# Statistics loads of x inside a phase: both halves issued by SyncE

### What does this kernel compute?

```python
x = x + _L0_conv_ref(_gn(x), ...)    # group norm (32 groups), masked 3x3 convolution
x = x + _L1_conv_ref(_gn(x), ...)    # group norm, then:
    x1, x2 = x[:, :16], x[:, 16:]
    x1 = _dwconv(x1, w_1xk, ...)     # 31 taps along the rows
    x1 = _dwconv(x1, w_kx1, ...)     # 31 taps along the columns
    out = gelu(einsum('bchw,oc->bohw', concatenate((x1, x2)), w1) + b1)
```

### What was edited?

Inside a phase, ScalarE no longer issues the load of the second half of a statistics chunk; SyncE issues it right behind its load of the first half. The wait, the buffers, the bytes and the semaphore counts are as before.

```diff
@@ SyncE, phase
                     if stats and j + ahead + 1 < CH:
-                        load_stats(sp, m + 1, j + ahead + 1, (0,))
+                        load_stats(sp, m + 1, j + ahead + 1, both)
@@ ScalarE, phase
                         load_x(act, m + 1, j + 6 - CH, (1,))
-                    ahead = SB if mix else SA0
-                    if stats and j + ahead + 1 < CH:
-                        load_stats(act, m + 1, j + ahead + 1, (1,))
                     if mix:
                         if j % DG == 0 and j // DG + 2 < CH // DG:
                             load_d(j // DG + 2)
                         if j + 1 < CH:
                             gelu(j + 1)
```

### What does the profiler show before the change?

One profiled execution on the slowest core, in us unless ns is written; L12 is line 12 of the kernel. 1 busy time (PEld: TensorE's weight loads), 2 busy tenths in 40 slices (PEclk: granted clock), 3 DMA queues, 4 the chain that ended last, 5 costly groups with the idle time before them and its releaser, 6 DMA issues.

```text
span 4854.2 us, 150897 instructions
## 1 busy us (share of the span) xinstructions
PE 3650.7 (75%) x60162; PEld 2654.7 (55%) x60162; DVE 3142.7 (65%) x4937; ACT 2184.3 (45%) x2845; POOL 17.7 (0%) x36
## 2 busy tenths in 40 slices
PE   2877868778687786877868678687686867868896
PEld 1664655546455564654646546455464554646662
DVE  6856757567575675756757567575575756758583
ACT  1334545445454454534545435454454543545555
POOL 0000000000000000000000000000000000000000
PEclk9988988889898898988989889898898988989896
DMA  9767777777777777777777777777777777777667
GB/s 212 188 162 171 185 191 180 192 172 183 186 181 191 172 186 190 182 185 170 192 187 183 192 167 194 181 183 195 167 199 172 187 195 168 206 170 184 171 175 206
DMA packets 414676, 892.64 MB, mean 184 GB/s; under 512 B 85316, under 2 KB 209348, under 8 KB 410308
## 3 DMA queue, kind: packets, MB, share of 16 engines
q1 hardware_dynamic: 234260, 522.44, 43.5%
q10 hardware_dynamic: 179632, 359.62, 29.2%
HBM read 569.77 MB, written 311.95 MB: 182 GB/s over the span
## 4 chain that ended last, share of the span: by engine, by line
issue 90%; DMA 3%; PE 3%; ACTq 1%; DVE 1%; SPq 1%; ACT 1%; POOL 0%; POOLq 0%; DVEq 0%
DMA x<-s_x_split 2%; PE ps L552 1%; DMA gt<-in_x 1%; ACTq L399 1%; PE ps L644 1%; PE ps L646 0%; PE ps L574 0%; DVE st L681 0%; SPq L238 0%; DMA s_dw_out<-dwt 0%; DMA x<-s_dw_out 0%; ACT gt L416 0%; POOL v L336 0%; ACTq L390 0%; DMA zt<-s_x_split 0%
## 5 line engine op out<-in xcount | busy, mean ns | idle before, releaser
L552 PE MATMUL ps<-zh,wt 64*64 64x448 f16 (+1 forms) x34560 | 1994.8, 360 | 84.8 <-issue 48.0
L552 PEld LDWEIGHTS ps<-zh,wt 64*64 64x64 f16 x34560 | 1337.0, 114 | 662.7 <-issue 371.8
L810 DVE SCALAR_TENSOR_TENSOR gt<-gt,v,x 128x896 f32<-128x896 f32 x434 | 498.6, 1149 | 1087.9 <-DMA x<-s_x_split 868.8
L574 PE MATMUL ps<-x,w1n 64*64 64x448 f32 x3584 | 560.5, 696 | 853.7 <-ACT gt L416 697.1
L552 PE MATMUL ps<-zl,wt 64*64 64x448 f16 (+1 forms) x17280 | 1122.1, 349 | 1.7 <-issue 1.7
L414 ACT ACTIVATE gt<-ps,v 128x448 f32<-128x448 f32 x434 | 274.9, 633 | 1531.5 <-issue 1285.6
L552 PEld LDWEIGHTS ps<-zl,wt 64*64 64x64 f16 x17280 | 680.4, 111 | 188.2 <-issue 27.5
L574 PEld LDWEIGHTS ps<-x,w1n 64*64 64x64 f32 x3584 | 136.4, 153 | 1023.8 <-issue 1006.6
L821 DVE SCALAR_TENSOR_TENSOR x<-ps,v,xt 64x448 f32<-64x448 f32 x896 | 611.7, 683 | 13.2
L357 ACT ACTIVATE zh<-xt,v 128x896 f16<-128x896 f32 x448 | 509.2, 1137 | 215.2 <-PE ps L552 80.0
L416 ACT ACTIVATE gt<-ps,v 64x448 f32<-64x448 f32 x868 | 545.7, 629 | 10.8
(11 more groups left out here) (95 smaller groups left out, 1401.4 us busy)
## 6 DMA issues: line engine op xcount, KB each, us to landing
out_y<-gt SPq DMA_DIRECT2D x868, 224.0 KB, 2.9
xs<-in_x SPq DMA_DIRECT2D x463, 224.0 KB, 5.5
xt<-in_x SPq DMA_DIRECT2D x454, 224.0 KB, 5.2
xt<-in_x ACTq DMA_DIRECT2D x442, 224.0 KB, 4.4
xs<-in_x ACTq DMA_DIRECT2D x229, 224.0 KB, 5.4
s_x_split<-x ACTq DMA_DIRECT2D x896, 56.0 KB, 4.1
zt<-s_x_split SPq DMA_DIRECT2D x256, 196.0 KB, 5.9
s_dw_out<-dwt ACTq DMA_DIRECT2D x256, 196.0 KB, 2.8
```

What stands on the lines that cost most here:

```text
L552: ins = nc.tensor.matmul(ps[tile_of(h, g), conv_bank(c) + g, e * W:(e + nr) * W], wt[halves[h], hl, 3 * ky + kx, :], zz[halves[h], row:row ...
L574: ins = nc.tensor.matmul(ps[tile_of(h, g), mix_bank(n, j) + g, 0:N], w1n[halves[h], :], x1[halves[h], r:r + 2, :], start=True, stop=True)
L810: dve_.scalar_tensor_tensor(result(n, j), result(n, j), col(B0), x1[:, BL * j:BL * j + BL, :], ALU.add, ALU.add).then_inc(sum_done, 1)
```

### How long did it take before?

| what | before |
|---|---|
| median of 3 runs | 4853.3 us |
| profiled execution | 4856.01 us |
| its span | 4854.2 us |
| TensorE (PE) busy | 3650.7 us, 75% |
| VectorE (DVE) busy | 3142.7 us, 65% |
| ScalarE (ACT) busy | 2184.3 us, 45% |
| granted TensorE clock | 0.875 |
| DMA | 892.64 MB, mean 184 GB/s |

### What did the forecast say?

A loop through VectorE's statistics, ScalarE's load issue and the restore was taken to set the pace; 12 x 14 x (10.5 - 7.6) = 487 us saved gave about 4366, stated as 4360 us, range 4240 to 4520.

### What happened to the run time?

New time over old: 0.8657, so faster.

| | before | after |
|---|---|---|
| median, us | 4859.07 (4852.71 to 4866.94) | 4208.48 (4200.12 to 4210.81) |
| ratio | | 0.8657, 95% interval 0.8637 to 0.8678 |
| span of the profiled execution, us | 4854.2 | 4197.9 |
| granted TensorE clock | 0.875 | 0.923 |
| VectorE's sum: idle for the restore, us | 868.8 | 200.9 |

The account below looks back on a forecast made before the run.

Parts of the forecast that it names:

- The loop before: First half of each full phase: VectorE statistics, ScalarE's load issue, restore, next sum; 9.4 to 9.6 us, 10.5 with larger loads.
- The period after: A chunk in the first half of a phase: 6.2 us plus 1.15 statistics plus later restores, estimated at 7.6 us.
- the 12 periods: Twelve bound periods in each of 14 phases, each falling from 10.5 to 7.6 us: 487 us saved.
- Later landings on a busier DMA: Term in the 7.6 us period: something added for restores that land later on a busier DMA.
- TensorE's wait for gelu: TensorE's 47.3 us of waiting for gelu in the phase should mostly go.
- The way to slower: Both halves in SyncE's queue land late, VectorE waits: 0.4 us per period, 67 us, about 4920 us; slower 0.03.

### Why the prediction missed its range

It foretold a faster kernel, by the right mechanism, and too small a gain: 4360 us (4240 to 4520) against 4208.48. The step that failed is the time of a period after the change: 7.6 us were said, 6.89 measured.

**The main cause, shown.** In ScalarE's instruction order, the load of half a statistics chunk stood ahead of the restore (the small load that brings the untouched split channels back for VectorE's sum), and it had to wait until VectorE had ended its statistics, which follow the sum. Sum, statistics, load, restore, next sum made a loop of one period: 9.32 us in a plain turn, where VectorE's own steps need 6.28 and the turn takes 6.31 after the change. With the same load on the same engine, only moved behind the gelu, the kernel took 4167.2 us against 4842.9 for the kernel before: the gain of the change (4208.5 against 4859.1) is there without moving any issue to SyncE. On the changed kernel, that wait alone put back ahead of the restore, with no load behind it, made 4380.9 us; an equal load of x ahead of the restore, without that wait, made 4268.9; waiting there for one chunk less made 4200.1. With the wait in its place and the load moved from ahead of the restore to right behind it, the kernel before took 4381.5. Only both together, wait and then transfer ahead of the restore, cost nearly the whole: with 4 KB in place of 224 it took 4809.4.

**The loop before.** The prediction read it rightly: the restore's issue 0.8 us after the statistics, 6.6 more to the next sum, 9.4 to 9.6 in all in plain turns, against a mean of 9.32. In every fourth turn the restore queues behind two larger loads, those of the filtered planes (the split channels after filtering). With these, the mean of 12 periods was 10.5 us in the phase that was read and 10.3 over all 14, which made the sum 31 us too large.

**The period after: the step that failed.** The prediction took 6.2 us per chunk from a late stretch of a phase, where no statistics loads were said to be left, added 1.15 for statistics and a quarter of a microsecond for later landings, and had 7.6. Measured were 6.31 us in plain turns and 6.89 in the mean of all, and the 0.7 us between 7.6 and 6.89, in 168 turns, are 119 us. The 6.2 was a mean that held two turns with statistics, and turns slowed by something else (means of 7.8, 6.8 and 8.4 us among ones of 5.4), so that statistics and delays were put in twice. Two undisturbed sums and two around a delay in that stretch of the kernel before:

```profile
1426.36 1.15 DVE L810 SCALAR_TENSOR_TENSOR gt<-gt,v,x 128x896 f32<-128x896 f32 x1
1431.71 1.15 DVE L810 SCALAR_TENSOR_TENSOR gt<-gt,v,x 128x896 f32<-128x896 f32 x1
...
1465.85 1.14 DVE L810 SCALAR_TENSOR_TENSOR gt<-gt,v,x 128x896 f32<-128x896 f32 x1
1474.12 1.15 DVE L810 SCALAR_TENSOR_TENSOR gt<-gt,v,x 128x896 f32<-128x896 f32 x1 [1.21 <-DMA x<-s_x_split]
```

The bound stood in the trace of before: VectorE's six steps of a turn run from 1355.08 us, where the sum starts, to 1361.45 when nothing holds them, 6.37 us. The first and the last of the five behind the sum:

```profile
1356.14 1.15 DVE L681 BATCH_NORM_STATS2 st<-xs 128x6 f32<-128x448 f32 x2
...
1360.37 1.08 DVE L784 TENSOR_TENSOR zl<-z,zh 128x896 f16<-128x896 f32 x1
```

After the change every fourth turn, behind the loads of the filtered planes, took 2.3 us longer. With a quarter of that, which was known only afterwards, the bound gives 6.95 us a period and 12 x 14 x (10.5 - 6.95) = 596 us in the 12 periods, where the prediction had 487 and the traces show 575.

**What the sum left out.** It counted only the 12 periods from the third to the fifteenth sum of a phase. The two before them gave 3.1 us and those behind them 2.8, together 83 us over 14 phases, a miss of the same sign. So 487 - 31 + 119 + 83 gives the 658 us that the stretches add up to.

**Later landings on a busier DMA.** The prediction allowed for restores that land later. From issue to landing they did not get slower: 5.77 us in plain turns, 6.25 before, though the DMA moves 213 GB/s in the mean against 184, and the restore is issued 3.9 us earlier. Behind the loads of the filtered planes the sum still waits, and the turn takes 8.6 us. That puts the mean of all turns 0.58 us above a plain one, where the prediction had added a quarter of a microsecond. So the period without this term was 1.04 us too long (7.35 against 6.31), the term was 0.33 too short, and the second error hid a third of the first by luck.

**TensorE's wait for gelu** "should mostly go", and did: 47.3 us in the phase before, 13.7 after. The granted clock rose from 0.875 to 0.923 in the mean of the span; before, it was 0.83 from 1330 to 1380 us, where TensorE stood idle in each turn, and 1.00 (the 2.4 GHz level) from 1430 to 1480.

**The way to slower**, both halves landing late in SyncE's queue: VectorE's waits for statistics loads in `xs` were 80.0 us before and 75.8 after, so it did not come. The Trainium skill, "DMA: Bandwidth & Descriptors", section "Issuing engines are not separate DMA queues", says that transfers started by the scalar and the sync engine run on the same 16 DMA engines and interleave, so that starting them from both saves issue time only. The runs agree on the queue: with the load left on ScalarE behind the gelu the ratio was 0.8618, with it on SyncE 0.8657, and the intervals (0.8582 to 0.8654, 0.8637 to 0.8678) overlap. The same section calls the issue time usually small relative to the transfer. The traces agree: 0.48 us for the issue of a load that lands 5.4 us after it. Yet in a loop without room a transfer of 4 KB, with an issue of 0.58 us, went with 428 us.

**What stays open.** Between the kernel with the wait alone (4381 us) and the kernel before (4843) lie 462 us. The load's own issue time, 0.63 us in 168 turns, is 106 us. The rest is that the restore, issued that much later, also lands later: 6.25 us after its issue instead of 3.99 in plain turns. Why it lands later was not shown. SyncE issues two loads of 224 KB in each turn, and one of them goes out 0.23 us ahead of the restore. Exchanging the load of x and the store in SyncE's order put the half load of statistics there instead of the load of x. That gave 111 us in the kernel before, and no gain clear of noise in the changed one. It did not take both loads away from the restore, so their full share is unknown. So are the shares of the store and of the interplay of the issuing engines. Nor does a run separate the issue time of the 4 KB transfer from the transfer itself.

### What carries over to other kernels?

Look, in each engine's order, at what stands ahead of the instruction the critical engine waits for: a wait there that belongs to another buffer ties two chains together. If it is met only in the same turn, it makes a loop, and where the latencies around it add up to more than the engine's own work, they set the period (9.3 us here, against 6.3). Move it behind, or wait for a count that is a turn older, before moving work between engines. To price the removal, add the busy steps of the engine that sets the pace next, in one turn; a mean over another stretch brings its own delays along.

### What did the runs show that was not expected?

- A transfer of 4 KB costs nearly as much as one of 224 KB where it stands ahead of another in a loop: 4809 against 4843 us, and 4381 without it. 0.84 us more until the restore's issue (3.22 against 2.38) came with 1.5 us more until it landed (5.51 against 3.99).
- Wait and load together cost far more than apart: 172 us for the wait alone, 60 us for an equal load without the wait, 651 together (185, 78 and 650 by the ratios).
- Behind two transfers of 224 KB in the same queue the restore of 2 x 56 KB lands 7.7 us after its issue in the changed kernel, against 5.8 in the other turns, and every fourth turn is 2.3 us longer for it.
